# Gathering the A adapters from the inputs and splitting them per tile, in a two-layer LoRA kernel

**Profile.** The page is one execution under the profiler, slowest core; times in us unless marked ns, Lnnn a source line. Parts: engine busy times, 40 slices in busy tenths (PEclk is TensorE's granted clock), DMA queues, the critical chain, the costliest instruction groups (busy, mean ns, idle before and its releaser), DMA issues.

```text
span 978.5 us, 19145 instructions
## 1 busy us (share of the span) xinstructions
PE 964.6 (99%) x5382; PEld 864.0 (88%) x5382; DVE 629.1 (64%) x1980; ACT 217.6 (22%) x331; POOL 237.3 (24%) x455
## 2 busy tenths in 40 slices
PE   7999999999999999999999999999999999999997
PEld 5878888799999999999999999999999999999997
DVE  5786654776666666666666666666666666666662
ACT  4544444221111111111111111111111111111111
POOL 2000101232223222222222222222222222223112
PEclk9999999999999999999999999999999999999999
DMA  8889977877667766676666666667666666666643
GB/s 277 280 282 232 322 272 235 221 196 199 188 187 199 193 193 196 196 196 194 188 183 196 186 191 189 189 186 195 190 191 192 182 185 185 190 184 195 186 138 97
DMA packets 156981, 197.60 MB, mean 202 GB/s; under 512 B 88403, under 2 KB 117844, under 8 KB 155540
## 3 DMA queue, kind: packets, MB, share of 16 engines
q1 hardware_dynamic: 110304, 99.36, 37.6%
q10 hardware_dynamic: 29092, 53.05, 17.5%
q0 software_dynamic: 17552, 44.79, 14.3%
HBM read 137.48 MB, written 59.64 MB: 201 GB/s over the span
## 4 chain that ended last, share of the span: by engine, by line
PE 95%; DVE 3%; DMA 1%; issue 0%; ACT 0%; SPq 0%; DVEq 0%; ACTq 0%
PE acc L1208 26%; PE rot L1118 9%; PE rot L1119 9%; PE rot L1120 9%; PE acc L1118 7%; PE acc L1119 7%; PE acc L1120 7%; PE aux L1119 4%; PE aux L1118 4%; PE aux L1120 4%; PE rot L1192 2%; PE aux L1192 1%; PE acc L1192 1%; DVE t_blocks L984 1%; PE rot L1132 1%; DMA a_sb<-a 1%
## 5 line engine op out<-in xcount | busy, mean ns | idle before, releaser
L1208 PE MATMUL acc<-wd,z_hi 128*128 128x272 f32 x1364 | 227.7, 288 | 0.0
L1208 PEld LDWEIGHTS acc<-wd,z_hi 128*128 128x128 f32 x1364 | 195.0, 188 | 0.8
L1119 PE MATMUL rot<-wg,xs_hi 128*128 128x480 f32 (+3 forms) x384 | 144.1, 375 | 0.0
L1120 PE MATMUL rot<-wg,xs_lo 128*128 128x480 f32 (+3 forms) x384 | 143.8, 374 | 0.0
L1118 PE MATMUL rot<-wg,xs_hi 128*128 128x480 f32 (+3 forms) x384 | 143.8, 374 | 0.0
L1208 PE MATMUL acc<-wd,z_lo 128*128 128x272 f32 x682 | 140.8, 287 | 0.0
L984 DVE STREAM_TRANSPOSE t_blocks<-t_rep 32x64 f32<-32x64 f32 x512 | 121.0, 236 | 7.7
L485 POOL DMA_DIRECT2D out<-res x124 | 62.4, 503 | 189.2 <-DVE res L1044 174.1
L453 POOL DMA_DIRECT2D xt_in<-x_scratch x128 | 69.3, 541 | 153.6 <-issue 153.6
L1208 PEld LDWEIGHTS acc<-wd,z_lo 128*128 128x128 f32 x682 | 106.4, 188 | 0.0
L995 DVE STREAM_TRANSPOSE t_blocks<-td_rep 32x32 f32<-32x32 f32 x480 | 97.4, 203 | 7.2
(11 more groups left out here) (237 smaller groups left out, 1552.2 us busy)
## 6 DMA issues: line engine op xcount, KB each, us to landing
act_scratch<-y ACTq DMA_DIRECT2D x31, 704.0 KB, 4.1
z<-act_scratch ACTq DMA_DIRECT2D x124, 176.0 KB, 4.5
b_sb<-b_scratch SPq DMA_DIRECT2D x128, 128.0 KB, 2.6
b_sb<-b_scratch SPq DMA_DIRECT2D x128, 120.0 KB, 2.4
b_sb<-b_scratch SPq DMA_DIRECT2D x128, 96.0 KB, 2.3
adn_sb<-adn_scratch SPq DMA_DIRECT2D x64, 176.0 KB, 4.5
x_scratch<-y_out SPq DMA_DIRECT2D x8, 1024.0 KB, 5.0
xt_in<-x_scratch POOLq DMA_DIRECT2D x128, 64.0 KB, 2.3
```

What stands on the lines that cost most here:

```text
L1119: nc.tensor.matmul(out, wh, xl, start=False, stop=False, skip_group_check=True)
L1120: return nc.tensor.matmul(out, wl, xh, start=False, stop=last, skip_group_check=True)
L1208: mm = nc.tensor.matmul(down_ps[h], part[:, f], wd[:, w, h * DH:(h + 1) * DH], start=(f == 0 and part is z_hi and w == 0), stop=False, ski ...
```

**Old kernel.**

- median of 3 runs: 980.52 us (980.16 to 983.03)
- the profiled execution's own time: 979.97 us
- its span: 978.5 us
- granted TensorE clock, mean: 0.999
- busy: TensorE matmul: 964.6 us (99%)
- busy: VectorE: 629.1 us (64%)
- busy: ScalarE: 217.6 us (22%)
- busy: GpSimd: 237.3 us (24%)
- DMA: 197.60 MB, mean 202 GB/s, 156981 packets, 88403 of them under 512 B

**Reference program.**

```python
x = x + L0(x, itok_B_0_7)          # x W^T + 2 * sum over the top 2 experts of gate * (x A_e^T) B_e^T
def lora_add(base, inp, A, B):     # layer 1, adapter itok_B_2_6 of each batch, 16 adapters
    Ab, Bb = A[0][idx], B[0][idx]
    t = einsum('bri,bni->bnr', Ab, inp)
    return base + einsum('bor,bnr->bno', Bb, t) * 0.5
gate = lora_add(x @ W_gate.T, x, A_gate, B_gate)
up   = lora_add(x @ W_up.T,   x, A_up,   B_up)
act  = silu(gate) * up
x = x + lora_add(act @ W_down.T, act, A_down, B_down)
```

**Patch.** A of gate and up and A of down are no longer among the side pieces: 7 side pieces are left, 19 pieces in all, with one side piece for every two of `wg`. The scratch tensors of A are gone. For each tile the two adapters' A are gathered from the inputs, unsplit, into `a_sb` (new) and `adn_sb` (half as wide as before); ScalarE writes the high parts into `wg` and `wd`, and VectorE the low parts. Runs of A of gate and up that were written as 128 B are now 512 B long. TensorE waits for the low parts in place of the landing or the copy.

```diff
-OTHERS = ([("agu", h, 0) for h in range(2)] + [("adn", q, 0) for q in range(4)] + [("bdn", 0, 0)]
-          + [("bgu", h, fb) for h in range(2) for fb in range(NB)])
+OTHERS = [("bdn", 0, 0)] + [("bgu", h, fb) for h in range(2) for fb in range(NB)]
-PIECES = [p for n in range(N_WGU) for p in (OTHERS[n], ("wgu", n // 3, n % 3))] + [OTHERS[N_WGU]]
+PIECES = [p for n in range(N_WGU // 2) for p in (OTHERS[n], ("wgu", 2 * n // 3, 2 * n % 3), ("wgu", (2 * n + 1) // 3, (2 * n + 1) % 3))]
+PIECES += [OTHERS[N_WGU // 2]]
-BEFORE, BEHIND = (0,) * 8, (2, 4, 4, 4, 4, 4, 3, 0)
+BEHIND = (2, 3, 3, 2, 3, 3, 3, 0)
...
-        adn_sb = sb("adn_sb", [P, NA, 2 * NF * R1], F32R)
+        a_sb, adn_sb = sb("a_sb", [P, NA, KD * 2 * R1]), sb("adn_sb", [P, NA, NF * R1])
...
+        def a_parts():
+            hi, low = (w[:, :, 0:AW].rearrange("p k (a c) -> p a k c", a=NA) for w in (wg_hi, wg_lo))
+            return hi, low, a_sb[:].rearrange("p a (k c) -> p a k c", k=KD)
+
+        def adn_parts(f0, f1):
+            both = wd[:].rearrange("p (f two) c -> p f two c", two=2)[:, f0:f1]
+            hi, low = (both[:, :, h, D:].rearrange("p f (a r) -> p a f r", a=NA) for h in range(2))
+            return hi, low, adn_sb[:, :, f0 * R1:f1 * R1].rearrange("p a (f r) -> p a f r", r=R1)
...
 gather_a:
-                    sp.dma_start(wg[:, :, 2 * R1 * j:2 * R1 * j + 2 * R1].bitcast(F32),
-                                 a_dram[bass.ds(e, 1)].rearrange("e p (k c) -> (e p) k c", c=2 * R1)).then_inc(a_landed, 16)
+                    sp.dma_start(a_sb[:, j], agu[:, bass.ds(e * (KD * 2 * R1), KD * 2 * R1)]).then_inc(a_landed, 16)
 gather_adn:
-                    sp.dma_start(adn_sb[:, j].bitcast(F32),
-                                 adn_dram[bass.ds(e, 1)].rearrange("e p c -> (e p) c")).then_inc(adn_landed, 16)
+                    sp.dma_start(adn_sb[:, j], adn[:, bass.ds(e * (NF * R1), NF * R1)]).then_inc(adn_landed, 16)
 sync, slot:
-                    sp.wait_ge(t_summed, i + 1)
+                    sp.wait_ge(a_lo_done, i + 1)
                     gather_a(two)
...
-                    sp.wait_ge(adn_copied, i - 1)
+                    sp.wait_ge(adn_lo_done, i - 1)
                     gather_adn(earlier_two)
 scalar:
+            def a_hi(i):
+                after(act, t_summed, i)
+                act.wait_ge(a_landed, 16 * NA * (i + 1))
+                hi, _, src = a_parts()
+                nc.scalar.copy(hi, src).then_inc(a_hi_done, 1)
...
                 if c == NCH - 1:
                     tile_hi(0, 0)
+                    a_hi(0)
...
                 if at == 0:
                     for q in WD_ORDER[:4]:
                         split_wd_hi(q)
+                    a_hi(1)
                     silu(0, s, 0)
...                                    (slot 1: a_hi(2) ahead of silu(1, s, 0))
                     turn_act(i - 1)
                     if has(at, 1):
+                        a_hi(i + 1)
                         tile_hi(i + 1, 1 - s)
                     split_act(i - 1)
...
 split_act, and two calls in slot NT:
-                place_adn(i)
+                adn_hi(i)
-                nc.scalar.copy(wd[:, w0:w1, D:].rearrange("p f (b r) -> p b f r", b=NA),
-                               adn_sb[:, :, w0 * R1:w1 * R1].rearrange("p b (f r) -> p b f r", r=R1)).then_inc(adn_copied, 1)
+                hi, _, src = adn_parts(f0, f1)
+                nc.scalar.copy(hi, src).then_inc(adn_hi_done, 1)
 vector:
+            def a_lo(i):
+                dve.wait_ge(a_hi_done, i + 1)
+                hi, low, src = a_parts()
+                lo(low, src, hi, a_lo_done)
+
+            def adn_lo(i, f0=0, f1=NF, n=0):
+                dve.wait_ge(adn_hi_done, i + 1 + n)
+                hi, low, src = adn_parts(f0, f1)
+                lo(low, src, hi, adn_lo_done)
...
                     tile_lo(0, 0)
+                    a_lo(0)
...
                     dve.wait_ge(y_zeroed, 1)
+                    a_lo(1)
                     hidden(0, s, 0, at)
...
                     hidden(1, s, 0, at)
+                    a_lo(2)
                     tile_lo(2, 1 - s)
                     hidden(1, s, 1, at)
                     split_z(0)
+                    adn_lo(0)
...
                     if has(at, 1):
+                        a_lo(i + 1)
                         tile_lo(i + 1, 1 - s)
...
                     if not has(at, 0):
+                        if at == NT:
+                            adn_lo(NT - 1, 0, FT[1][0])
+                            adn_lo(NT - 1, FT[1][0], n=1)
                         take_last_td(at - NT + 1)
                     else:
                         turn_td(i - 2)
                         split_z(i - 1)
+                        adn_lo(i - 1)
                         hidden(i, s, 0, at)
...
 tensor:
-            pe.wait_ge(split_lo_done, N_WGU)
+            pe.wait_ge(split_lo_done, NP)
...
-                    pe.wait_ge(adn_copied, i + 1)
+                    pe.wait_ge(adn_lo_done, i + 1)
                     pe.wait_ge(z_lo_done, i + 1)
...
-                    pe.wait_ge(a_landed, 16 * NA * (i + 1))
+                    pe.wait_ge(a_lo_done, i + 1)
                     pe.wait_ge(xs_lo_done, i + 1)
```

More of the change, by code:

```diff
@@ L38 @@
 WGU_COLS = ((0, 1024), (1024, 1024), (2048, 2 * F - 2048))
-OTHERS = ([("agu", h, 0) for h in range(2)] + [("adn", q, 0) for q in range(4)] + [("bdn", 0, 0)]
-          + [("bgu", h, fb) for h in range(2) for fb in range(NB)])
+OTHERS = [("bdn", 0, 0)] + [("bgu", h, fb) for h in range(2) for fb in range(NB)]
 N_WGU = KD * 3
-PIECES = [p for n in range(N_WGU) for p in (OTHERS[n], ("wgu", n // 3, n % 3))] + [OTHERS[N_WGU]]
+PIECES = [p for n in range(N_WGU // 2) for p in (OTHERS[n], ("wgu", 2 * n // 3, 2 * n % 3), ("wgu", (2 * n + 1) // 3, (2 * n + 1) % 3))]
+PIECES += [OTHERS[N_WGU // 2]]
 NP = len(PIECES)
 NSTAGE = 4
-BEFORE, BEHIND = (0,) * 8, (2, 4, 4, 4, 4, 4, 3, 0)
-STORES = {"agu": 1, "adn": 1, "bdn": 2, "bgu": 1}
+BEHIND = (2, 3, 3, 2, 3, 3, 3, 0)
+STORES = {"bdn": 2, "bgu": 1}
 def stored_before(n):
-    return sum(STORES[PIECES[m][0]] for m in range(n % 4, n, 4))
+    return sum(STORES[OTHERS[m][0]] for m in range(n // 3 % 2, n // 3, 2))
 def stored_all(s):
-    return sum(STORES[PIECES[m][0]] for m in range(2 * s, NP, 4))
+    return sum(STORES[OTHERS[m][0]] for m in range(s, len(OTHERS), 2))
 def build(nc, xT, lang, adapter, w0, a0, b0, wr, wgu, wdn, agu, adn, bgu, bdn, out):
@@ L71, in build @@
     act_dram = scratch("act_scratch", (P, FP))
-    a_dram = scratch("a_scratch", (E1, P, KD * 2 * 2 * R1))
-    adn_dram = scratch("adn_scratch", (E1, P, NF * 2 * R1))
     b_dram = [scratch(f"b_scratch{fb}", (E1 * 2 * R1, 2 * FN[fb])) for fb in range(NB)]
@@ L226, in build @@
         yx_stored, res_landed, out_stored = sem("yx_stored"), sem("res_landed"), sem("out_stored")
-        a_landed, adn_landed, bd_landed, adn_copied = sem("a_landed"), sem("adn_landed"), sem("bd_landed"), sem("adn_copied")
+        a_landed, adn_landed, bd_landed = sem("a_landed"), sem("adn_landed"), sem("bd_landed")
+        a_hi_done, a_lo_done, adn_hi_done, adn_lo_done = sem("a_hi_done"), sem("a_lo_done"), sem("adn_hi_done"), sem("adn_lo_done")
         b_landed = [sem(f"b_landed{fb}") for fb in range(NB)]
@@ L244, in build, with pieces_of @@
         block = ctx.enter_context(nc.Block())
[L246 to L251, removed]
-            return range(first, first + BEHIND[c])
-        def pieces_of(c):
-            return range(pieces_before(c).start, pieces_behind(c).stop)
+        def pieces_of(c):
+            first = sum(BEHIND[:c])
+            return range(first, first + BEHIND[c])
+        def a_parts():
[5 more added lines that the diff above has]
+            return hi, low, adn_sb[:, :, f0 * R1:f1 * R1].rearrange("p a (f r) -> p a f r", r=R1)
         def slots(eng, slot):
@@ L277, in store_piece @@
                 sp.wait_ge(split_lo_done, n + 1)
[L278 to L285, removed]
+                src, done = parts[n // 3 % 2].bitcast(F32), parts_stored[n // 3 % 2]
+                if kind == "bdn":
                     for half in range(2):
@@ L421, in load_piece @@
                     src = wgu[:, h, at:at + width]
[L422 to L426, removed]
                 elif kind == "bdn":
@@ L522, in split_hi @@
                 kind, h, fb = PIECES[n]
-                src, dst = stage[n % NSTAGE], parts[n // 2 % 2]
+                src, dst = stage[n % NSTAGE], parts[n // 3 % 2]
                 act.wait_ge(stage_landed[n % NSTAGE], 16 * (n // NSTAGE) + 16)
                 if kind != "wgu":
-                    after(act, parts_stored[n // 2 % 2], 16 * stored_before(n))
+                    after(act, parts_stored[n // 3 % 2], 16 * stored_before(n))
                 if kind == "wgu":
@@ L529, in split_hi @@
                     ins = nc.scalar.copy(wg_hi[:, h, AW + at:AW + at + width], src[:, 0:width])
[L530 to L535, removed]
                 else:
@@ L562, in _ @@
```

(23 more changed lines are left out.)

**After the run.** New time over old: 0.9981, so close to no change.

| | before | after |
|---|---|---|
| median | 980.34 us (20 runs, 978.42 to 983.03) | 978.32 us (20 runs, 977.24 to 980.31) |
| ratio, 95% interval | | 0.9981 (0.9973 to 0.9988): 1.9 us faster (1.2 to 2.6) |
| profiled execution, time and span | 979.97 us, 978.5 us | 979.32 us, 977.8 us |
| busy: TensorE, VectorE, ScalarE | 964.6, 629.1, 217.6 us | 963.4, 650.4, 213.5 us |
| DMA | 197.60 MB, 88403 packets under 512 B | 180.16 MB, 22675 under 512 B |

The two profiled executions differ by 0.7 us, the medians by 2.0 us. So the traces of one execution each can't hold the whole result.

A forecast was written before the change was run, and what follows sets the result against it. TensorE was taken to bound the kernel, busy for all 600.00 us from 300 to 900 us. The sum was 980.5 - 0.3 (layer 0) + 0.6 (hand-over) = 980.8 us, range 979.4 to 982.8 us.

The forecast's parts named there:

- TensorE hardly waits for them: I give back 0.3 us: Layer 0, six of 13 side pieces dropped: the only stall behind such splits is 0.3 us, at hg_lo, so 0.3 us gained.
- The steady stretch should keep its length: Steady stretch, 300 to 900 us: VectorE's added subtractions, about 1 us a tile, and ScalarE's copy fit into idle time; no change.
- TensorE waits for no transfer in the steady stretch: Steady stretch: smaller gathers relieve the DMA engines, but TensorE waits for none there, so nothing is gained.
- About 0.6 us lost: Hand-over to tile 1: ScalarE's copy of A delays the first silu to near 178.5 us, and TensorE's product waits: 0.6 us.
- way to the other side: Hand-over: load lands 3 us later, silu and split slip, TensorE stalls twice, 984 us; slower by over 0.3% had chance 0.08.

**Why the prediction was wrong.**

The change was predicted to move nothing: 980.8 us, from 0.3 us gained in layer 0 and 0.6 us lost at the hand-over. It took 978.32 us, a ratio of 0.9981 (0.9973 to 0.9988), and the range of 979.4 to 982.8 us missed it.

**The main cause of the gain is layer 0.** In the kernel before, the two stores of B of down to scratch (1 MB) were issued at 80.9 us, inside a stretch from about 76 to 88 us in which the DMA engines moved 88 GB/s (52 GB/s after the change), and landed after 18.0 us. ScalarE's next split into the same buffer waited for them until 99.7 us, 3.24 us long, and from there to TensorE ran a chain with hardly any time to spare: the split on VectorE, the gated product, its high part (hg_hi) and its low part (hg_lo). In the traced execution hg_lo was ready 0.26 us before TensorE came to the products that use it. In another one of the same kernel, which took 986.3 us, the stores landed after 23.2 us; TensorE waited 4.8 us for hg_lo and then ran at half clock, and the chunk took 26.90 us in place of 19.39 us. After the change there are no A pieces ahead of it, so the stores of B of down are issued at 21.6 us and land in 7.9 us, and no split waits for a store later.

With the changed layer 0 alone the kernel took 978.84 us where the kernel before took 981.04 us, ratio 0.9976 (0.9962 to 0.9989), and in a second session 0.9978 (0.9964 to 0.9992). In that second session leaving out the two stores alone, with all splits of A in place, gave 0.9980 (0.9968 to 0.9993). In a third, where the kernel before took 979.16 us, leaving them out gave 1.0005 (0.9996 to 1.0015). The mean granted clock of each execution fits both results. It was 0.995 in the one that took 986.3 us. Of the kernel before, 12 of 101 executions had 0.997 or less, but none of the 15 in that third session; of the kernels without these stores in the slow stretch, 1 of 97 had it.

So it is shown that layer 0 gives the gain, and that late stores stall TensorE by this chain. That the stores make up most of the 2 us between the medians rests on one session of two, and their wait wasn't separated from their traffic. The median executions of the kernel before had a clock of 0.998 or more, so if they lost by these stores at all, it was by shorter waits, and no trace caught one of them.

**"TensorE hardly waits for them: I give back 0.3 us"** is the step that failed. It read the one wait for hg_lo in TensorE's list, 0.3 us, as what layer 0 costs; the changed layer 0 alone gave 2.2 us by the ratios. Even in the traces it was 0.5 us, since the third chunk took 20.01 us before and 19.48 us after. Above all, a wait that ended just in time in one execution was counted as costing nothing, when it hung on a DMA that took 18 us. The three times given before the prediction, 980.16 to 983.03 us, were no clear sign of it: the 20 times of the changed kernel spread as far, 977.24 to 980.31 us, and the first gate transposes alone came anywhere from 21.7 to 24.3 us in the eleven traces, whatever the kernel. Only more runs show a difference: 29 runs of the kernel before spread over 6.6 us in one session, the 20 of the changed kernel over 3.1 us.

**"The steady stretch should keep its length"** failed too, by 27 ns a slot. The reasons given held: TensorE is busy 600.00 of 600 us, and VectorE took 0.86 us more a slot where about 1 us was forecast. But the new tiles are 384 B smaller, the tiles behind them moved, and the same matmuls then follow each other a little faster: 25.073 us a slot in place of 25.100, and 19.360 in place of 19.387 us a chunk. Moving the tiles of the kernel before by 384 B, with no instruction changed, gave 25.073 us; padding the changed kernel by 384 B gave 25.100 us. Over 30 slots and 8 chunks that is 1.0 us, worked out from the traces. The times are too coarse to show it: the kernel with moved tiles stands at 0.9994 (0.9981 to 1.0008) of the kernel before.

**That TensorE waits for no transfer in the steady stretch** held. With the old 128 B gathers of A added to the changed kernel as dead traffic, the DMA share went from 0.61 back to 0.69 and the slot stayed at 25.073 us. The Trainium skill ("SBUF — State Buffer", section "SBUF: two separate sides") says that engine ports and DMA ports are disjoint, so that neither slows the other. By that rule the dead loads should cost TensorE nothing, and the trace agrees, with 727.13 us for 29 slots both ways.

**"About 0.6 us lost" at the hand-over** had the right place and the wrong size: 1.2 us, from 43.55 to 44.74 us between the last gate transposes and the first product of down (in the traces of the changed kernel with dead loads added, and with 384 B of padding, it was 0.9 and 1.5 us). The load of A for tile 1 did better than forecast: ScalarE's copy of it was done at 176.5 us, which is 177.4 us on the time scale of before, since the last gate transposes come 0.9 us earlier after the change; the forecast was 178.0 us. But behind the copy came the table load for silu, 1.28 us, which before had run at 170.13 us in idle time, and the silu ended at 178.25 us, or 179.1 us on the scale of before, not near 178.5 us. The term was mis-sized because the table load, which follows the copy in ScalarE's order, was left out of it. The Trainium skill ("ScalarE: Activation LUTs", section "What ACT_TABLE_LOAD costs") gives about 1283 ns for such a load, and both traces have 1.28 us. It adds a drain of about 1380 ns to each change of table set, and here none shows: the load began 0.01 us behind the copy, and the silu 0.01 us behind the load. With the copy moved behind the first splits of wd the changed kernel took 977.09 us beside 978.34 us for the changed kernel with the early copy and dead loads in the same session, and the stretch was 43.64 us.

The account: -2.2 us for layer 0 (the two sessions' ratios), -1.0 us for the placement, +1.2 us for the hand-over, in all -2.0 us; measured -1.9 us (-1.2 to -2.6). The first term is from timed runs, the other two from traces. The intervals of the first reach from -0.8 to -3.7 us, so the sum agrees but doesn't prove each share.

The prediction's way to the other side, a load of A for tile 1 landing 3 us later and 984 us in all, was not seen; in the trace after the change these loads took 2.6 us.

**What to carry to other kernels.**

A wait that ends just before the critical engine needs its result isn't free when a DMA of 10 us and more stands behind it: look in the profile for the longest landings, see which buffer they hold, and how little later they would have to land to stall that engine (0.26 us here). Count that as a risk that one trace doesn't price, and look at the mean clock of many executions: a lower value in some of them points to such waits. When a change puts a copy ahead of the first activation of a stage, follow the table load to where it goes. And when tiles change size, compare the period of the steady loop before crediting the change itself: move the tiles alone in one experiment.

**What the runs showed of the hardware.**

- The pace of a stream of matmuls depends on where the tiles lie. With most tiles 384 B lower in SBUF and not an instruction changed, 29 slots took 727.14 us in place of 727.88 us, alike in every slot. Which operand it is, and what in its address, wasn't tried.
- In all eleven traces the DMA engines have a slow stretch that begins at 75 to 78 us and ends between 84 and 92 us, with 2 us at 230 to 250 GB/s inside it in the five traces with the old layer 0. It moved 88 GB/s from 76 to 88 us before and 52 GB/s after, with 391 and 296 GB/s in the 16 us behind it. What causes it, and why its length differs from execution to execution, stays open.
- After TensorE's 4.8 us without work the granted clock fell from 1.00 (2.4 GHz) to 0.50 (1.2 GHz) and came back to 1.00 by 116 us, so that a wait of 4.8 us cost 7.5 us; in between, such products started 0.43 us apart in place of 0.23 us. The Trainium skill ("TensorE: Matmul & The Clock Gate", section "Part 1: The HAM clock gate (the "warmup" mystery)") says that the clock has just these two levels and falls to the lower when the engine idles; the trace agrees, with 0.50 from 108 to 112 us.
